# One activation for gate times sigmoid and fewer bounds in the last feed-forward block of a decoder

### Which function is being tuned?

```python
def _layernorm(x, axis=-1, eps=1e-05):
    m = jnp.mean(x, axis=axis, keepdims=True)
    v = jnp.var(x, axis=axis, keepdims=True)
    return (x - m) / jnp.sqrt(v + eps)
...
    def _act_quant(x):
        scale = 127.0 / jnp.clip(jnp.max(jnp.abs(x), axis=-1, keepdims=True), 1e-05)
        xq = jnp.clip(jnp.round(x * scale), -128.0, 127.0) / scale
        return x + jax.lax.stop_gradient(xq - x)

    def _bitlinear(x, w):
        return jnp.einsum('bsi,oi->bso', _act_quant(x), _weight_quant(w))
    gate = jax.nn.silu(_bitlinear(x, w_gate))
    up = _bitlinear(x, w_up)
    return _bitlinear(gate * up, w_down)
...
x = x + _L1_ffn_ref(_layernorm(x, axis=-1), L1_ffn_w_gate, L1_ffn_w_up, L1_ffn_w_down)
```

### Which lines change?

ScalarE's function becomes Silu, which gives gate times sigmoid, and VectorE's product of gate and sigmoid goes; the product with up reads ScalarE's result. The bounds go at both places where tokens are rounded; at the first of them, adding and subtracting MAGIC become one operation. The product with up is written into two buffers in turn.

```diff
--- before.py
+++ after.py
@@ -1578,7 +1578,7 @@
 
             def gate(t):
                 act.wait_ge(on("gu1_made"), t + 1)
-                fn(g1s[:, t % 2, :], bank((5, 2)[t % 2], I1)[0:TOK, :], ACT.Sigmoid, scale=tst[:, 6, t:t + 1]).then_inc(on("g1_sig"), 1)
+                fn(g1s[:, t % 2, :], bank((5, 2)[t % 2], I1)[0:TOK, :], ACT.Silu, scale=tst[:, 6, t:t + 1]).then_inc(on("g1_sig"), 1)
 
             gate(0)
             gate(1)
@@ -2106,8 +2106,7 @@
             ts(tst[:, 6, :], tst[:, 4, :], f1_s[0:TOK, 1, 0:1], None, ALU.mult).then_inc(on("tail_dve"), 1)
             link(ts(tst[:, 7, :], tst[:, 4, :], f1_s[0:TOK, 1, 1:2], None, ALU.mult))
             link(tt(xn1[:, :, :], xn1[:, :, :], wide(5), ALU.mult))
-            link(ts(xn1[:, :, :], xn1[:, :, :], MAGIC, MAGIC + 127.0, ALU.add, ALU.min))
-            ts(xq1[:, :, :], xn1[:, :, :], MAGIC - 128.0, MAGIC, ALU.max, ALU.subtract).then_inc(on("tail_dve"), 1)
+            ts(xq1[:, :, :], xn1[:, :, :], MAGIC, MAGIC, ALU.add, ALU.subtract).then_inc(on("tail_dve"), 1)
 
             def output(t):
                 dve.wait_ge(on("d1_made"), t + 1)
@@ -2115,15 +2114,13 @@
 
             for t in range(TT):
                 dve.wait_ge(on("g1_sig"), t + 1)
-                gate, up = g1t[:, 0, :], g1t[:, 1, :]
-                link(stt(gate, bank((5, 2)[t % 2], I1)[0:TOK, :], tst[:, 6, t:t + 1], g1s[:, t % 2, :], ALU.mult, ALU.mult))
-                link(stt(up, bank((6, 3)[t % 2], I1)[0:TOK, :], tst[:, 7, t:t + 1], gate, ALU.mult, ALU.mult))
+                up = g1t[:, t % 2, :]
+                link(stt(up, bank((6, 3)[t % 2], I1)[0:TOK, :], tst[:, 7, t:t + 1], g1s[:, t % 2, :], ALU.mult, ALU.mult))
                 link(red(st[0:TOK, 4:5], up, AX.X, ALU.max, apply_absolute_value=True))
                 link(ts(st[0:TOK, 5:6], st[0:TOK, 4:5], 1e-5, 1.0 / 127.0, ALU.max, ALU.mult))
                 link(dve.reciprocal(st[0:TOK, 6:7], st[0:TOK, 5:6]))
                 link(ts(st[0:TOK, 8 + t:9 + t], st[0:TOK, 5:6], f1_s[0:TOK, 1, 2:3], None, ALU.mult))
                 link(ts(up, up, st[0:TOK, 6:7], MAGIC, ALU.mult, ALU.add))
-                link(ts(up, up, MAGIC + 127.0, MAGIC - 128.0, ALU.min, ALU.max))
                 if t:
                     dve.wait_ge(on("tq_turned"), t)
                 ts(tq1[:, :], up, MAGIC, None, ALU.subtract).then_inc(on("tq_quant"), 1)
```

### What did one profiled run look like?

One profiled execution on the slowest core, in us unless ns is written; L12 is line 12 of the kernel. 1 busy time (PEld: TensorE's weight loads), 2 busy tenths in 40 slices (PEclk: granted clock), 3 DMA queues, 4 the chain that ended last, 5 costly groups with the idle time before them and its releaser, 6 DMA issues.

```text
span 881.5 us, 10566 instructions
## 1 busy us (share of the span) xinstructions
PE 811.6 (92%) x3727; PEld 571.9 (65%) x3727; DVE 611.0 (69%) x895; ACT 540.5 (61%) x1008; POOL 246.4 (28%) x150
## 2 busy tenths in 40 slices
PE   4788999999999999878888899999999999999986
PEld 2455565566565656546777656888888888888653
DVE  1947889899899984476767785766767767551137
ACT  1343666666666561255777648797897978777211
POOL 4250000000000002000000103676767767678400
PEclk9889999999999999999999999999999999999987
DMA  5626536445436111610000000110101100000000
GB/s 132 140 59 139 118 91 142 107 100 135 110 90 137 41 35 37 215 35 18 1 0 1 4 24 4 28 36 14 48 2 48 34 16 22 2 23 23 1 0 11
DMA packets 48203, 48.98 MB, mean 56 GB/s; under 512 B 32110, under 2 KB 41782, under 8 KB 48149
## 3 DMA queue, kind: packets, MB, share of 16 engines
q1 hardware_dynamic: 42885, 45.71, 21.2%
q10 hardware_dynamic: 5265, 2.60, 1.2%
HBM read 28.67 MB, written 0.50 MB: 33 GB/s over the span
## 4 chain that ended last, share of the span: by engine, by line
PE 68%; DVE 15%; ACT 7%; DMA 6%; issue 2%; POOL 1%; ACTq 0%; POOLq 0%; SPq 0%; DVEq 0%
PE ps L913 13%; PE ps L757 11%; PE ps L850 5%; DMA scratch<-SH 5%; PE ps L1136 4%; PE ps L897 4%; PE ps L898 4%; PE ps L899 4%; PE ps L743 3%; PE ps L935 3%; PE ps L721 3%; PE ps L644 3%; DVE MX L1744 2%; DVE prob_room L1786 2%; DVE MXC L1717 1%
## 5 line engine op out<-in xcount | busy, mean ns | idle before, releaser
L634 POOL TENSOR_TENSOR PL<-P,PH 125x896 fp32r<-125x896 f32 x96 | 208.9, 2176 | 110.7 <-ACT PH L1420 110.6
L757 PE MATMUL ps<-prob_room,CX 125*97 125x448 f32 (+1 forms) x384 | 175.4, 539 | 0.0
L1294 ACT ACTIVATE prob_room<-ps,col_top 125x448 f32<-125x448 f32 x192 | 119.5, 632 | 45.2 <-PE ps L743 45.0
L1786 DVE SCALAR_TENSOR_TENSOR prob_room<-prob_room 125x448 f32<-125x448 f32 x192 | 112.1, 618 | 24.5 <-ACT prob_room L1294 15.9
L1717 DVE TENSOR_REDUCE MXC<-ps 128x2 f32<-128x1000 f32 (+1 forms) x77 | 88.3, 1147 | 53.4 <-PE ps L850 53.3
L1417 ACT ACTIVATE P<-ps,col_top 125x896 f32<-125x896 f32 x96 | 96.9, 1009 | 42.4 <-PE ps L899 41.9
L1744 DVE TENSOR_REDUCE MX<-ps 112x1 f32<-112x1500 f32 x64 | 109.3, 1711 | 12.0 <-PE ps L721 11.4
L743 PE MATMUL ps<-QS,KS 98*125 98x224 f32 x384 | 115.5, 383 | 1.1 <-DMA QS<-scratch 1.0
L743 PEld LDWEIGHTS ps<-QS,KS 98*125 98x125 f32 x384 | 69.8, 187 | 58.1 <-issue 46.4
L1420 ACT ACTIVATE PH<-ps,col_top 125x896 fp32r<-125x896 f32 x96 | 96.0, 1000 | 0.0
L622 POOL MEMSET CTH<- 1x1500 f32 x2 | 2.6, 1343 | 260.5 <-PE ps L743 260.5
(11 more groups left out here) (378 smaller groups left out, 1456.7 us busy)
## 6 DMA issues: line engine op xcount, KB each, us to landing
KS<-KH SPq DMA_DIRECT2D x64, 187.5 KB, 3.7
RB<-scratch SPq DMA_DIRECT2D x14, 448.0 KB, 4.0
KS<-KL SPq DMA_DIRECT2D x32, 187.5 KB, 4.0
raw<-in_ctx_dram SPq DMA_DIRECT2D x8, 562.5 KB
CX<-in_ctx_dram SPq DMA_DIRECT2D x7, 562.5 KB
prob_room<-scratch SPq DMA_DIRECT2D x16, 224.0 KB, 3.1
wide_room<-in_L_attn_Whg_dram SPq DMA_DIRECT2D x4, 768.0 KB, 7.7
prob_room<-in_L_attn_Wo_dram SPq DMA_DIRECT2D x4, 384.0 KB, 8.2
```

The source lines that it names most:

```text
L634: pool.tensor_tensor(PL[g % 3][:, :, :], P1[g % 2][:, :, :], PH[g % 3][:, :, :].bitcast(F32), ALU.subtract).then_inc(on("p_split"), 1)
L757: mm(bank(6 + half, n)[0:CA, :], CX0[b % 4][:, kt, :], P[:, i % PB, 0:n], start=(kt == 0), stop=(kt == KT - 1)).then_inc(on("p_used"), 1)
L1294: fn(P[:, i % PB, 0:HALF], bank(3 + i % SB, HALF)[0:KP, :], ACT.Exp, bias=col_top[0:KP, 0:1]).then_inc(on("p_made"), 1)
L1786: stt(P[:, i % PB, 0:HALF], P[:, i % PB, 0:HALF], TOP_EXP, LB[half][0:KP, :], ALU.min, ALU.max).then_inc(on("p_clipped"), 1)
```

### How fast was the old version?

| what | value |
|---|---|
| median of three runs | 883.29 us (883.08 to 885.53) |
| the profiled execution's own time | 883.26 us |
| its span | 881.5 us |
| PE, DVE, ACT, POOL busy | 811.6, 611.0, 540.5, 246.4 us |
| last wait for the attention output ends | 844.38 us |
| group 0: first VectorE operation starts | 858.72 us |
| rounded values of groups 0, 1, 2, 3 are ready | 863.06, 867.30, 871.81, 876.32 us |
| fillers ahead of the turn of group 3 end | 876.39 us |
| table load ahead of the first gate sigmoid | 1.28 us, at 856.70 us |
| the output's transfer is issued | 878.65 us |

### Faster or slower?

New time over old: 0.9949, so faster.

The changed kernel takes 879.05 us (median of seven runs, 876.13 to 881.26) against 883.08 us for the kernel before (seven runs, 881.74 to 885.53): ratio 0.9949, 95% interval 0.9932 to 0.9965, which is 3.1 to 6.0 us of 883.08. The ratio is taken over all runs and differs a little from that of the medians. The profiled execution took 879.09 us, its span is 877.4 us.

A forecast was written before the change was run, and what follows sets the result against it. VectorE's dependent chain was taken to bound the last four groups; nine operations out give 5.3 us, of which TensorE may keep a part. Predicted: 883.3 less 5.1 is 878.2 us, range 877.0 to 880.9.

The forecast's parts named there:

- VectorE sets the pace, nine linked operations go, 5.3 us: Last four groups of 112 tokens: VectorE's gapless chain loses four products and five clamps, 4 x 1.21 + 0.45 = 5.3 us.
- From 5.3 to 5.1 us: TensorE's fillers before each turn may keep a part of the 5.3 us won on VectorE; 5.1 was forecast.
- ScalarE does the same work, behind one table load: Gate function in the last four groups: as many activations of the same shape, behind one table load as before.
- The one rival by which the kernel would have been slower: New function's table lacks the copy alternating with it: five more loads of 1.28 us, 884.6 us; chance of slower 0.02.
- VectorE needs 3.1 us for a group, 3.5 with the row it stores, and a round of TensorE takes about 3 us at full clock: Last groups: VectorE's time falls from 4.5 us; TensorE's round is turn, copy, down product, fillers; VectorE still leads.
- The clock stays at full, six times in ten, because shorter groups close a gap of 1.5 us: TensorE's clock fell behind a 1.5 us idle gap; shorter groups close most of it, full until near the end.
- At half clock TensorE would lead and only 3 us be won: Last groups: TensorE's round with fillers would take about 4.5 us at half clock, leaving about 3 us won.
- The long filler run would end 0.9 us late for the first turn, at no cost: Fillers behind the first group end about 0.9 us late, but nothing on VectorE needs that turn before its next rounding.

### Why was the prediction right?

The forecast was 878.2 us, 5.1 less than 883.3. Measured were 879.05 against 883.08, 4.0 by the medians and 3.1 to 6.0 by the ratio of 0.9949; measured again the change gave 5.1 us (3.1 to 7.1). The main cause was the one named, VectorE's chain; that the total came so close is in part luck, since 0.88 us that the clock gave in the last block and 2.18 us lost ahead of it were both left out.

**VectorE sets the pace, nine linked operations go, 5.3 us.** Right. This is the main cause of the gain. Counted in the traces, the four groups take 14.61 us in place of 19.62 from the gate function's table load on, and the rounding of the tokens 0.46 less: 5.47 us. The removed rows last 745 and 427 ns, 5.12 us for the nine; the other 0.35 us are some 0.04 us behind each, where the forecast had 0.02. With the gate's function alone changed to Silu and one product gone, the groups took 3.15 us less, with the bounds alone gone 1.85 less, together 5.00. With Silu on ScalarE but the product left on VectorE, unread, and the bounds kept, the stretch took 19.61 us and the kernel 1.0005 times its time before. The Trainium skill, page "VectorE: DVE Perf Modes", section "Rules for kernel authors", says of chained operations that their number is to be cut rather than their semaphores; the traces agree, 5.47 us for nine operations, nearly all of it their durations.

**From 5.3 to 5.1 us.** The 0.2 us taken off for TensorE is not worked out: 5.3 us at six in ten and 3 us at four in ten would make 4.4. No such loss was measured in the block.

**ScalarE does the same work, behind one table load.** Right: 682 ns against 683, and one load of 1,283 ns. The one rival by which the kernel would have been slower, a load at each change between Silu and the copy, did not occur. The Trainium skill, page "ScalarE: Activation LUTs", section "Table sets: the hidden batching unit", says that cheap functions such as copy stand in every set; by that, no reload was to be expected, and the trace shows none.

**VectorE needs 3.1 us for a group, 3.5 with the row it stores, and a round of TensorE takes about 3 us at full clock.** Groups followed each other by 3.00 and 3.26 us, and TensorE's round, from a turn to the end of the fillers behind it, took 2.78. The 3.5 was too high by its own terms: 4.5 less the 1.21 us that go in each group is 3.3. VectorE leads, as forecast.

**The clock stays at full, six times in ten, because shorter groups close a gap of 1.5 us.** It stayed: from the gate products on it was 1.00 in both traces of the changed kernel, and 0.50 at the end in both of the kernel before. The reason given for it is not borne out: with the chain kept at its old length and Silu in, the same gap of 1.47 us came and the clock stayed at 1.00. So this step came true without its reason being shown; what makes the clock fall in one kernel and not in the other stays open. Nor was the clock in the sum of 5.1 on the side of gain, and there it belongs: the gate products of the first groups ran partly at half clock before and at full after (0.46 us), and the turn and down product at the very end ran at half clock before and at full after (0.42 us). With the chain's 5.47 that makes the 6.35 us by which the block is shorter. The 0.46 us need not be the change's: ahead of the turn that these products follow TensorE had waited 2.61 us before and 0.87 us after, and 1.27 of those 1.74 us come from the long filler run in front, which no edit touches and which took 5.96 us before and 7.23 after.

**At half clock TensorE would lead and only 3 us be won.** Not shown, as the clock never fell there with the fillers in place. With the three short filler runs left out it did fall, and VectorE still led: groups 3.00, 3.26 and 3.26 us apart, and the ratio to the kernel before was 0.9937. So TensorE's real work alone does not hold VectorE up at half clock; whether fillers of 2.87 us on top would have is untested.

**The long filler run would end 0.9 us late for the first turn, at no cost.** It was not late in the changed kernel: at full clock it took 4.68 us in place of 5.42, and it began 0.4 us earlier against the table load. With Silu in, the product gone and the bounds kept it was 1.6 us late and cost nothing, as group 1 still followed without a pause.

**Where the last microseconds went.** The block won 6.35 us, the medians 4.0. In the profiled pair 2.18 us came back ahead of the block, 1.7 of them between 358 and 399 us, where the granted clock of two windows was 0.66 and 0.72 after and 1.00 before. No instruction there is changed, and the order of TensorE's work is the same. The loss arises at one place: eight filler matmuls took 5.47 us at half clock in place of 2.83, and the product behind them, whose input was ready at 359.5 us, began at 361.51; before it began as soon as VectorE had written that input. In eight traces of six kernels the stretch took 38.2 to 38.5 us where these fillers took 2.83, 38.7 and 38.8 where they took 4.1 to 4.2, and 39.8 to 40.2 where they took 5.47. The kernel before had 2.83 and 4.21 us there, the changed kernel 5.47 twice and, without its short fillers, 2.83. The same kernel, traced twice, began its last block at 844.38 and 847.05 us, and the changed one at 846.56 and 849.26; so a single run says little on 2 us. The Trainium skill, page "TensorE: Matmul & The Clock Gate", Part 1, says that it varies from run to run how many matmuls one kernel runs at the low clock; these pairs agree in kind, the eight fillers taking 2.83 us in one trace of the kernel before and 4.21 in the other. Whether the change itself adds something ahead of the block is open. In all six comparisons with the kernel before (the change twice, Silu alone, the bounds alone, Silu with the long chain, the change without its short fillers) the kernel's time fell by 0.4 to 1.9 us less than the traced block did; with Silu alone it was 1.9 us (0.7 to 3.1) where the block was 3.48 us shorter. A delay ahead of the block in the edited kernels, or a block that in most runs of the kernel before is shorter than the 34.27 us of its two traces, would both explain that, and no run here decides between them. The comparisons share runs of the kernel before, so they are fewer than six independent ones.

### What carries over to other kernels?

Where one engine works through a linked chain without a gap, each operation taken out is won with its whole duration, however busy another engine is in the span's average; check first that the engines fed by it have slack at both clock levels. Fillers issued ahead of a real product are cheap only while they end before its input is ready: here eight of them did at full clock and did not at half clock, where the product behind them began 2.0 us after its input was ready. A function that does a product on the way is free if the other function cost the same and needs one table load too. And when a gain of half a per cent is to be judged, lay the trace of the changed stretch beside the total: here the stretch repeated to 0.01 us while its start moved by 2.7.

### What did the runs show that was not expected?

- The clock's fall is not told by the gap alone: after 1.47 us of idle time it fell in two traces of the kernel before and stayed in the kernel with Silu and the old chain length, whose groups follow each other at the same pace.
- Filler matmuls of 1.51 us ahead of each of three groups, with results that nobody reads, changed nothing between the groups. In the one trace without them the end ran at half clock and took 0.42 us more.
- Eight fillers near 356 us, in a part that the change does not touch, took 2.83 us in some traces and 5.47 in others, and set how long the stretch up to 399 us took.
- The last block took 34.27 and 34.26 us in two traces of one kernel, 27.92 and 27.93 in two of the other.
